# One-hot packs of a weighted graph sum: three products in one instruction, and a sort, weight transposes and first packs moved

### What does this kernel compute?

```python
edge_index = jnp.stack([src, dst])                     # 103,125 edges, 3,125 nodes, 128 features
x = _layernorm(x + _L0_gnn_ref(x, edge_index, ...))    # complex layer, 66 neighbours summed
x = _layernorm(x + _L1_gnn_ref(x, edge_index, ...))    # normalised sum over edges
x = _layernorm(x + _L2_gnn_ref(x, edge_index, ...))    # maximum over edges, then an ffn
x = _layernorm(x + _L3_gnn_ref(x, edge_index, edge_weight, W))

def _L2_gnn_ref(...):
    h = x @ W_in_w + W_in_b
    diff = h[src] - h[dst]
    max_diff = segment_max(diff, dst)                  # 0 where a node has no edge
    h = concatenate([h, max_diff], axis=-1) @ W_upd_w + W_upd_b
    h = h @ W_out_w + W_out_b
    x = layer_norm(x + h, ln1_g, ln1_b)
    f = gelu(x @ ffn1_w + ffn1_b) @ ffn2_w + ffn2_b    # 128 -> 512 -> 128
    return layer_norm(x + f, ln2_g, ln2_b)

def _L3_gnn_ref(...):
    out = x @ W                                        # here: x @ L3_W, the table "rows3"
    # self-loops of weight 1 are appended to row, col and ew
    degree = segment_sum(ew, row) + 1.0
    norm = degree[row] ** -0.5 * ew * degree[col] ** -0.5
    return segment_sum(out[col] * norm[:, None], row)
```

### Which lines change?

The three products of a pack become one instruction over 3 x 6 x 76 elements. For it the doubled weights lie pack by pack, so ScalarE writes them with five instructions per group of packs instead of one. The payload sort's stages are dealt out over 196 of the 204 chunks. The transposes of the first weight array go from behind the ffn to ahead of it, its split into parts goes ahead of VectorE's work on the ffn's results, and the first four packs are made ahead of the table `rows3`.

```diff
--- before.py
+++ after.py
@@ -80,7 +80,8 @@
 WORK = [3 if s >= 10 else 2 for _, s in STAGES]
 SORTED_FIRST = 20
 DONE = sum(WORK[:SORTED_FIRST])
-BETWEEN = [[j for j in range(SORTED_FIRST, len(STAGES)) if (sum(WORK[:j]) - DONE) * CHUNKS // (sum(WORK) - DONE) == c]
+FREE_CHUNKS = 8
+BETWEEN = [[j for j in range(SORTED_FIRST, len(STAGES)) if (sum(WORK[:j]) - DONE) * (CHUNKS - FREE_CHUNKS) // (sum(WORK) - DONE) == c]
            for c in range(CHUNKS)]
 NVEC = 23
 PAIR_JOBS = -(-T // 2)
@@ -270,7 +271,7 @@
         weights_stage = [sort_memory[:, a:a + MW] for a in (STAGE0_AT, STAGE1_AT)]
         assert 8192 + 2 * CHUNKS0 <= RC * T and STAGE0_AT >= STAGE1_AT + MW and STAGE0_AT >= 5 * SF
         assert KIND_AT[1] + 5 * HALF <= 6 * SF
-        doubled_weighted = [doubled_memory[:, i, :].rearrange("p (k c two) -> p k c two", k=5, two=2) for i in range(2)]
+        doubled_weighted = [doubled_memory[:, i, :].rearrange("p (n k c two) -> p n k c two", n=WP, k=5, two=2) for i in range(2)]
 
         WLOW, WCODE = PACK * P, PACK * CW
         WMEMORY = (WLOW + 4 * WCODE) // 2
@@ -301,8 +302,9 @@
         ajobs += [(k, g) for k in ("xT1", "xT2", "hT") for g in range(G)]
         ajobs += [("mdT", 0)] + [job for g in range(G) for job in ([("mdT", g + 1)] if g + 1 < G else []) + [("uT", g)]]
         ajobs += [("yT", g) for g in range(G)]
+        ajobs += [("w0", j) for j in range(-(-MT // 4))]
         ajobs += [("ffn1", g, c) for g in range(G) for c in range(FFN // P)]
-        ajobs += [(k, j) for k in ("w0", "w1") for j in range(-(-MT // 4))]
+        ajobs += [("w1", j) for j in range(-(-MT // 4))]
         ajobs += [("xT3", g) for g in range(G)]
         vjobs = [("firsts", 0)]
         vjobs += [(k, g) for k in ("real", "res0", "rows1", "agg1", "rows2") for g in range(G)]
@@ -977,6 +979,16 @@
                         .then_inc(a_ready, 1)
 
 
+            def turn_weights(name, source, landed_sem, landed_at):
+                pe.wait_ge(landed_sem, landed_at)
+                for j in range(-(-MT // 4)):
+                    b = a_bank((name, j))
+                    for t in range(4 * j, min(4 * j + 4, MT)):
+                        mm = pe.transpose(b[0:CE, (t % 4) * MP:(t % 4 + 1) * MP], source[0:MP, t * CE:(t + 1) * CE],
+                                          ident[0:MP, 0:MP])
+                    mm.then_inc(a_ready, 1)
+
+            turn_weights("w0", weights_stage[0], whole_weights_loaded, 16)
             pe.wait_ge(loaded["ffn"], 32)
             hidden(0)
             for g in range(G):
@@ -991,16 +1003,6 @@
                     mm = pe.matmul(o, ones[0:1, :], vrow[0:1, VROW["f2b"], :], start=False, stop=True)
                 mm.then_inc(v_ready, 1)
 
-            def turn_weights(name, source, landed_sem, landed_at):
-                pe.wait_ge(landed_sem, landed_at)
-                for j in range(-(-MT // 4)):
-                    b = a_bank((name, j))
-                    for t in range(4 * j, min(4 * j + 4, MT)):
-                        mm = pe.transpose(b[0:CE, (t % 4) * MP:(t % 4 + 1) * MP], source[0:MP, t * CE:(t + 1) * CE],
-                                          ident[0:MP, 0:MP])
-                    mm.then_inc(a_ready, 1)
-
-            turn_weights("w0", weights_stage[0], whole_weights_loaded, 16)
             turn_weights("w1", weights_stage[1], window_weights_landed, 16 * MT * CR)
 
             turn_tiles("xT3", x_tile, a_bank, a_ready, x_next, 2 * G)
@@ -1009,7 +1011,7 @@
             def weighted_build(n):
                 low, code, _ = wpacks[n % WRING]
                 pe.wait_ge(wlow_ready[n % WRING], n // WRING + 1)
-                pe.wait_ge(wcode_ready[n % WRING], 3 * (n // WRING) + 3)
+                pe.wait_ge(wcode_ready[n % WRING], n // WRING + 1)
                 if n >= CBANKS:
                     pe.wait_ge(wtaken, n - CBANKS + 1)
                 for c in range(PACK):
@@ -1252,13 +1254,24 @@
             act.wait_ge(degrees_ready, 2)
             act.activation(nv[:, DINV, :], nv[:, DINV, :], ACT.Sqrt).then_inc(roots_ready, 1)
             take_groups("yT", lambda g: T1[:, gcols(g)])
+            take_turned(("w0",), weights_turned[0:1])
             for s in range(SLOTS):
                 act.wait_ge(stored[s], ROUNDS * 16)
             for g in range(G):
                 for c in range(FFN // P):
                     take(("ffn1", g, c), hid[g % 2][:, c, 0:GW[g]], ACT.Gelu, GW[g], bias=col("f0", c))
-            take_turned(("w0",), weights_turned[0:1])
             take_turned(("w1",), weights_turned[1:2])
+            def double_weighted(q):
+                kind, g = divmod(q, WG)
+                a, n = g * WP * PACK, len(packs_of(q))
+                for k in range(5):
+                    act.activation(doubled_weighted[q % 2][0:CE, 0:n, k, :, :], of_chunks[kind][0:CE, k, a:a + n * PACK]
+                                   .rearrange("p (n c o) -> p n c o", c=PACK, o=1).to_broadcast((CE, n, PACK, 2)), ACT.Copy)\
+                        .then_inc(wdoubled_ready, 1)
+
+            act.wait_ge(turned_loaded, 64)
+            act.wait_ge(parts_ready, 1)
+            double_weighted(0)
             root_of_variance()
             root_of_variance()
             take_groups("xT3", lambda g: T1[:, gcols(g)])
@@ -1269,16 +1282,6 @@
                 act.wait_ge(wsums_ready, q + 1)
                 act.activation((T2, T3)[kind][:, a:a + width], bank[q % 2][:, 0:width], ACT.Copy).then_inc(wz_taken, 1)
 
-            def double_weighted(q):
-                kind, g = divmod(q, WG)
-                a, n = g * WP * PACK, len(packs_of(q)) * PACK
-                act.activation(doubled_weighted[q % 2][0:CE, :, 0:n, :], of_chunks[kind][0:CE, :, a:a + n]
-                               .rearrange("p k (c o) -> p k c o", o=1).to_broadcast((CE, 5, n, 2)), ACT.Copy)\
-                    .then_inc(wdoubled_ready, 1)
-
-            act.wait_ge(turned_loaded, 64)
-            act.wait_ge(parts_ready, 1)
-            double_weighted(0)
             act.wait_ge(parts_ready, 2)
             for q in range(2 * WG):
                 if q + 1 < 2 * WG:
@@ -1814,33 +1817,7 @@
             dve.wait_ge(roots_ready, 2)
             step(dve.reciprocal(nv[:, DINV, :], nv[:, DINV, :]))
             step(dve.tensor_tensor(nv[:, DINV, :], nv[:, DINV, :], nv[:, 2, :], ALU.mult))
-            take_add("f", R1, R2)
-            layer_norm(R1, R3, gain="ln2_g", shift="ln2_b", plus=X)
-            all_stats(R3)
-            layer_norm(R3, X, x_next)
-
-
-            take_table("rows3", nv[:, DINV, :])
-
-            def weighted_one_hots(q, n):
-                kind = q // WG
-                low, code, found = wpacks[n % WRING]
-                of_own = doubled_weighted[q % 2][0:CE]
-                at = (n - packs_of(q)[0]) * PACK
-                own = slice(at, at + PACK)
-                if n >= WRING:
-                    dve.wait_ge(wbuilt, n - WRING + 1)
-                dve.tensor_tensor(pairs(found), values(of_own[:, 1, own, :], CW), each(CW), ALU.is_equal).then_inc(dve_step, 1)
-                steps[0] += 1
-                dve.tensor_tensor(pairs(low), values(of_own[:, 0, own, :], P), each(P), ALU.is_equal)\
-                    .then_inc(wlow_ready[n % WRING], 1)
-                dve.wait_ge(dve_step, steps[0])
-                for k in range(3):
-                    dve.tensor_tensor(pairs(code[:, k, :, :]), pairs(found), values(of_own[:, 2 + k, own, :], CW), ALU.mult)\
-                        .then_inc(wcode_ready[n % WRING], 1)
-
-            dve.wait_ge(turned_loaded, 64)
-            for kind in range(2):
+            def split_weights(kind):
                 dve.wait_ge(a_taken, AJ[f"w{kind}", -(-MT // 4) - 1] + 1)
                 high, mid, low = (weight_parts[kind][0:CE, k, :] for k in range(3))
                 rest = weights_turned[kind][0:CE, :]
@@ -1848,10 +1825,41 @@
                 step(dve.tensor_tensor(rest, rest, high, ALU.subtract))
                 step(dve.tensor_copy(mid, rest))
                 dve.tensor_tensor(low, rest, mid, ALU.subtract).then_inc(parts_ready, 1)
+
+            split_weights(0)
+            take_add("f", R1, R2)
+            layer_norm(R1, R3, gain="ln2_g", shift="ln2_b", plus=X)
+            all_stats(R3)
+            layer_norm(R3, X, x_next)
+
+
+            def weighted_one_hots(q, n):
+                kind = q // WG
+                low, code, found = wpacks[n % WRING]
+                of_pack = doubled_weighted[q % 2][0:CE, n - packs_of(q)[0], :, :, :]
+                if n >= WRING:
+                    dve.wait_ge(wbuilt, n - WRING + 1)
+                dve.tensor_tensor(pairs(found), values(of_pack[:, 1, :, :], CW), each(CW), ALU.is_equal).then_inc(dve_step, 1)
+                steps[0] += 1
+                dve.tensor_tensor(pairs(low), values(of_pack[:, 0, :, :], P), each(P), ALU.is_equal)\
+                    .then_inc(wlow_ready[n % WRING], 1)
+                dve.wait_ge(dve_step, steps[0])
```

(16 more changed lines are left out.)

### Where does the old version spend its time?

How to read it: one execution, slowest core, us unless ns; L and a number is a source line. 1 busy time by engine, 2 the same in 40 slices (tenths; PEclk the granted TensorE clock), 3 DMA queues, 4 the chain that set the end, 5 groups by cost and what they waited for, 6 DMA issues and landing times.

```text
span 3124.3 us, 44132 instructions
## 1 busy us (share of the span) xinstructions
PE 1943.1 (62%) x15844; PEld 1413.8 (45%) x15844; DVE 2440.3 (78%) x4881; ACT 679.9 (22%) x1235; POOL 1262.7 (40%) x1042
## 2 busy tenths in 40 slices
PE   6400799999979763333333333333276699989992
PEld 5300455555546432332332333233245577778772
DVE  7999655243899848877888888888644999999995
ACT  3100444201027311111111111111022233334330
POOL 0000300330003017777777777777571000008993
PEclk9755799998889855555555555555568799999996
DMA  1000221132211015555555555455610000000001
GB/s 45 0 0 19 89 84 74 44 130 108 114 72 43 7 44 141 153 150 153 147 148 152 147 149 155 143 149 148 152 46 3 1 2 2 2 2 23 2 2 42
DMA packets 158413, 241.37 MB, mean 77 GB/s; under 512 B 68578, under 2 KB 85620, under 8 KB 155821
## 3 DMA queue, kind: packets, MB, share of 16 engines
q10 hardware_dynamic: 59328, 108.03, 10.9%
q0 software_dynamic: 32832, 60.12, 8.3%
q1 hardware_dynamic: 66093, 71.03, 6.8%
HBM read 154.90 MB, written 84.17 MB: 77 GB/s over the span
## 4 chain that ended last, share of the span: by engine, by line
DVE 30%; POOL 28%; PE 24%; issue 12%; DMA 5%; ACT 1%; POOLq 0%; SPq 0%; ACTq 0%; DVEq 0%
POOL shared L600 20%; POOL T L627 8%; PE bank L767 6%; DVE R L1839 6%; PE bank L886 4%; DVE sort_memory L1430 3%; PE bank L770 3%; DVE sort_memory L1431 3%; DVE R L1835 3%; DMA shared<-table,idx 2%; PE bank L743 2%; DVE R L1833 2%; DMA idx<-m_dram 2%; PE bank L683 1%; PE bank L685 1%
## 5 line engine op out<-in xcount | busy, mean ns | idle before, releaser
L600 POOL DMA_INDIRECT shared<-table,idx x816 | 823.9, 1010 | 408.9 <-issue 239.9
L850 PE MATMUL bank<-ident,shared 128*128 128x128 f32 x816 | 227.4, 434 | 680.1 <-DMA shared<-table,idx 680.1
L627 POOL DMA_INDIRECT T<-row_scan,last_row x50 | 277.3, 5547 | 758.5 <-DMA row_scan<-T 743.8
L850 PEld LDWEIGHTS bank<-ident,shared 128*128 128x128 f32 x816 | 145.8, 217 | 761.4 <-DMA shared<-table,idx 756.7
L1625 DVE TENSOR_TENSOR_SCAN shared<-shared,bank 128x512 f32<-128x512 f32 x204 | 261.1, 1280 | 190.9 <-PE bank L850 119.9
L1839 DVE TENSOR_TENSOR R<-R,doubled_memory 99x456 bf16<-99x456 bf16 x1050 | 402.9, 539 | 0.0
L1024 PE MATMUL bank<-shared,R 128*128 128x216 f32 (+1 forms) x1500 | 343.5, 359 | 0.0
L1197 ACT ACTIVATE shared<-bank 128x512 f32<-128x512 f32 x204 | 121.8, 597 | 962.8 <-PE bank L858 960.7
L1017 PE MATMUL bank<-R 99*128 99x75 bf16 x6300 | 282.2, 201 | 59.6 <-issue 32.6
L1017 PEld LDWEIGHTS bank<-R 99*128 99x128 bf16 x6300 | 253.5, 99 | 131.6 <-issue 109.5
L1290 ACT ACTIVATE shared<-bank 128x450 f32<-128x450 f32 x350 | 196.8, 563 | 358.7 <-PE bank L1017 358.6
(11 more groups left out here) (351 smaller groups left out, 2847.0 us busy)
## 6 DMA issues: line engine op xcount, KB each, us to landing
shared<-restart_max ACTq DMA_DIRECT2D x208, 256.0 KB, 3.6
scan<-shared ACTq DMA_DIRECT2D x204, 256.0 KB, 3.3
shared<-count_dram SPq DMA_DIRECT2D x10, 2812.5 KB, 9.8
count_dram<-shared SPq DMA_DIRECT2D x7, 2812.5 KB, 8.5
shared<-table,idx POOLq DMA_INDIRECT x816, 3.3
idx<-m_dram SPq DMA_DIRECT2D x204, 2.0 KB
T<-keep_rows SPq DMA_DIRECT2D x2, 1575.0 KB, 6.9
row_scan<-T SPq DMA_DIRECT2D x12, 256.0 KB, 3.1
```

The lines of the kernel that those rows point to most:

```text
L600: pool.indirect_dma_start(rows[:, s, j, :], None, table_dram, bass.IndirectOffsetOnAxis(ap=idx[s][:, j:j + 1], axis=0))\
L627: pool.indirect_dma_start(whole_rows[:, t, :], None, row_scan, bass.IndirectOffsetOnAxis(ap=last_row[:, t:t + 1], axis=0))\
L850: mm = pe.transpose(bank[s][:, j:512:4], rows[:, s, j, :], ident[:, :])
```

### How long did it take before?

| | before |
|---|---|
| time, median of 3 | 3126.37 us (3116.47 to 3126.82) |
| the profiled execution: time, span | 3126.14 us, 3124.3 us |
| busy over the span | VectorE 2440.3 us (78%), TensorE 1943.1 (62%), GpSimd 1262.7 (40%), ScalarE 679.9 (22%) |
| busy in the 40 us from 2700 to 2740 | VectorE 40.00 us, TensorE 37.15, ScalarE 14.82, TensorE clock 1.00 |
| busy in the 40 us from 2200 to 2240 | VectorE 25.77 us, GpSimd 22.40, TensorE 14.24, ScalarE 3.58, TensorE clock 0.50 |

### What was predicted before the run?

The prediction took VectorE to set the pace of the loop over 350 packs. It summed 40 + 6 + 3 - 1.5 to about 48 us, from 3126.4 to 3078 us, range 3052 to 3100.

### Did it help?

The kernel now needs 1.6% less time.

The changed kernel takes 3072.05 us (median of 4 runs, 3066.58 to 3079.59), the kernel before, on the same chips, 3121.72 us (4 runs, 3116.47 to 3126.82): a ratio of 0.9843, 95% interval 0.9811 to 0.9874, 49.7 us less.

A forecast was written before the change was run, and what follows sets the result against it.

The forecast's parts named there:

- Main cause: Loop over 350 packs: one product of 1,368 elements takes 0.79 us instead of 0.91, saving 42 us, counted as 40.
- The other side: Merged product in the pack loop runs at one element a cycle, 1.5 us, ending near 3320 us; slower given 0.05.
- Weights and first packs: Between ffn and pack loop: split and early packs save 6 us together, transposes ahead of the ffn cost 1.5.
- the split: Between table and first pack: one weight-array split moves into VectorE's idle time during the ffn, about 4 us saved.
- the transposes: Ahead of the ffn: three banks of transposes and their evictions add about 1.5 us on the path.
- the first packs: Ahead of the loop: packs made while TensorE prepares the table fill another 2 us of VectorE's time.
- The end of the sort: Before the last scan: the sort's last stage, directly ahead on the chain, ends earlier and gives back about 3 us.
- The end follows the loop: Kernel's end: first whole-row gather stays on GpSimd until VectorE's loop is nearly over, other 24 follow; end moves with loop.

### Why was the prediction right, and where its terms were off?

The forecast was 3078 us, and 3072.05 was measured, against 3121.72 before. The 6 us between them come mostly from the starting point: the forecast took its 48 us from 3126.4, which lies at the upper end of the runs of the kernel before (3114.12 to 3126.82). Where the time went is read from five points of each profile. The table has microseconds between them; each column is one profiled execution:

| stretch | before | single product alone | moved work alone, three products | moved work, two products | changed kernel |
|---|---|---|---|---|---|
| start to last scan of the max pass | 2242.3 | 2236.7 | 2236.5 | 2238.2 | 2239.4 |
| last scan to first ffn matmul | 93.0 | 94.6 | 96.1 | 96.9 | 93.4 |
| ffn to the fifth pack | 121.1 | 120.7 | 115.8 | 116.0 | 117.0 |
| fifth pack to the end of the first gather (end of the loop) | 594.1 | 548.8 | 594.2 | 571.7 | 549.0 |
| from there to the end | 73.7 | 73.4 | 73.4 | 73.4 | 73.4 |

**Main cause: right, and somewhat undersized.** The three products of a pack had held VectorE 0.91 us, one instruction over the same elements was priced at 0.79 us, and the loop was held to be bound by VectorE; 42 us in 350 packs, counted as 40. The loop became 45 us shorter (594.1 to 549.0), because every pack spares two instructions of 0.068 us each on an engine that hardly ever stands still there: 1.692 to 1.556 us a pack, the means over the loop. With the single product put in alone the kernel took 3077.01 us against 3120.73, and its loop 548.8 us; with three products put back into the changed kernel it took 3117.17 us and the loop 594.2; with two products 3094.58 us and 571.7, half-way. So the gain is neither of the moved work nor of the new layout of the doubled weights. The term was too small because 0.12 us a pack was forecast and 0.136 measured, 47 us in the 346 packs of the loop. The 2 us that the forecast took off for TensorE were sized well: VectorE's waits for it grew from 0.4 to 2.8 us, which leaves the 45 us. An instruction is priced here together with the semaphore increment that it carries; no run parts the two.

The Trainium skill, page "VectorE: DVE Perf Modes", section "The TRN2 errata", gives a VectorE instruction from SBUF to SBUF 58 cycles at 0.96 GHz plus its elements divided by the mode's factor. By that page two elements a cycle make estimates of 0.30 us for 456 elements, 0.46 for 768 and 0.77 for 1,368. The traces agree, with 0.31, 0.47 and 0.78 us from start to start. The page's 58 cycles make an estimate of 0.060 us an instruction; the runs show 0.068 for each one taken away, and the measurement decides.

**The other side did not come.** The fear was that the merged product, whose `found` repeats over the three parts and whose weights repeat over a code's columns, would run at one element a cycle, near 3320 us. It runs at the rate of the single ones: from 456 to 1,368 elements the start-to-start time grows from 0.31 to 0.78 us, 0.52 ns an element, as from 456 to 768 in the comparisons.

**Weights and first packs: the split and the transposes right, the first packs wrong.** One split in idle time was to save 4 us, packs ahead of the table another 2, and the first transposes ahead of the ffn to cost 1.5. Of the splits, 7.9 us stood ahead of the loop before and 3.9 do now, as forecast. Ahead of the ffn ten transposes stand between those of its input and the first ffn matmul, 1.75 us in the trace, so the cost was sized well. The stretch from the ffn to the fifth pack became 4.1 us shorter (5.3 with three products), which with the transposes leaves 2.4 to 3.6 us net of 4.5.

The early packs are the step that missed. They filled a wait of VectorE's of 1.56 us, in the first of these two rows of the kernel before, and the table ended with the start of the second:

```profile
2436.26 0.69 DVE L1607 TENSOR_TENSOR R<-bank,nv 128x512 f32<-128x512 f32 x1 [1.56 <-PE bank L683]
...
2441.79 0.71 DVE L1847 CAST sort_memory<-shared 99x1050 bf16<-99x1050 f32 x1
```

But the four packs took 6.2 us, and the table's matmuls wait for banks that VectorE frees only behind them. Behind that stand TensorE ran at half its clock. The windows view, changed kernel, ahead of and behind the end of that stand (the number behind GpSimd's is the granted clock):

```profile
2436.00:2439.40 3.40, 0.00 (x0) 0.00 (x0) 3.36 (x8) 0.00 (x0) 0.00 (x0) 0.75 0.00 0
2439.40:2442.00 2.60, 2.56 (x12) 2.60 (x13) 1.85 (x6) 0.00 (x0) 0.00 (x0) 0.50 0.00 0
```

and the same table's matmuls in the kernel before:

```profile
2435.00:2438.00 3.00, 3.00 (x29) 3.00 (x28) 1.52 (x5) 0.77 (x2) 0.00 (x0) 1.00 0.00 0
2438.00:2441.00 3.00, 2.85 (x26) 2.65 (x24) 2.57 (x7) 0.00 (x0) 0.00 (x0) 1.00 0.00 0
```

Before, TensorE went through the table at a granted clock of 1.00 (2.4 GHz); now it stood idle from 2436.0 to 2439.4 and went on at 0.50 (1.2 GHz). VectorE waited for it in three places, 2.3 us together. In the changed kernel:

```profile
2438.61 1.41 DVE L1610 TENSOR_TENSOR R<-bank,nv 128x512 f32<-128x512 f32 x2
...
2441.52 0.69 DVE L1610 TENSOR_TENSOR R<-bank,nv 128x512 f32<-128x512 f32 x1 [0.65 <-PE bank L685]
...
2443.22 0.69 DVE L1610 TENSOR_TENSOR R<-bank,nv 128x512 f32<-128x512 f32 x1 [0.89 <-PE bank L685]
...
2444.81 1.02 DVE L1610 TENSOR_TENSOR R<-bank,nv 128x512 f32<-128x512 f32 x2 [0.77 <-PE bank L685]
...
2445.87 0.70 DVE L1824 CAST sort_memory<-shared 99x1050 bf16<-99x1050 f32 x1
```

The table took VectorE 7.3 us (2438.61 to 2445.87) where it had taken 5.5 (2436.26 to 2441.79), and 6.5 us in the three other kernels with early packs. So of the 1.56 us that the packs filled, 0.9 to 1.7 were paid back at once: the forecast's 2 us became somewhere between a loss of 0.2 us and a gain of 0.6.

**The end of the sort: not shown.** The forecast gave 3 us to a sort that ends ahead of the last scan, as its last stage stood directly ahead of that scan on the chain. In that one profile it did: TensorE's chunk was ready at 2238.67 and the scan began at 2242.34, behind the stage. Here are those three rows of the kernel before:

```profile
2237.56 1.11 PE L850 MATMUL bank<-ident,shared 128*128 128x128 f32 x4 [5.05 <-DMA shared<-table,idx]
...
2241.01 1.30 DVE L1442 COPY_PREDICATED sort_memory<-above,sort_memory 128x512 f32<-128x512 uint8 x1
2242.34 1.28 DVE L1625 TENSOR_TENSOR_SCAN shared<-shared,bank 128x512 f32<-128x512 f32 x1
```

With the single product alone, which has the same old sort plan, the sort stage was done before TensorE was, and nothing was lost:

```profile
2235.10 1.31 DVE L1443 COPY_PREDICATED sort_memory<-above,sort_memory 128x512 f32<-128x512 uint8 x1
...
2235.45 1.11 PE L850 MATMUL bank<-ident,shared 128*128 128x128 f32 x4 [5.91 <-DMA shared<-table,idx]
...
2236.65 1.28 DVE L1626 TENSOR_TENSOR_SCAN shared<-shared,bank 128x512 f32<-128x512 f32 x1 [0.24 <-PE bank L850]
```

Over the profiles the last scan began at 2242.3 and 2236.7 us with the old plan, at 2236.5, 2238.2 and 2239.4 with the new one. One execution's profile made a chance delay of 3.7 us look like a fixed one. The denser sort cost nothing that can be seen either.

**The sum.** The moved work as a whole, forecast as 7.5 us, was worth 3.6 us by the run with three products (3117.17 against 3120.73, interval reaching zero) and 5.0 us by the difference between the changed kernel and the single product alone (3072.05 against 3077.01; four runs each, whose ranges overlap, taken beside different runs of the kernel before). Neither time tells it clearly from nothing; the traces show the 2.4 to 3.6 us above. The product's share was 45 us in the loop and 43.7 in the whole time, forecast as 40. The two errors nearly cancel, which is luck: 48 us forecast, 49.7 measured.

**The end follows the loop: right.** It was forecast that the first gather of whole rows would stay on GpSimd until the loop was over, and the end so move with it. It lasted 206 us, and the last stretch of the kernel is 73.4 to 73.7 us in every profile. When VectorE was made to stop once inside the loop, until all 25 gathers had landed, the gather ended 0.8 us after VectorE's last record, and the total stayed at 3071.17 us.

### What carries over to other kernels?

Where an engine never stands still, count its instructions and price each from start to start: joining several over the same elements gave 0.068 us for each one removed, 45 us over a loop of 350 packs, where the work moved around it gave 3.6 to 5.0 us, hardly told from nothing. A stage that ends last in one profile of a pass of gathers may do so by chance; look at a second profile before counting it. And ahead of filling an engine's wait with other work, see whom it keeps waiting: here four early packs filled a wait of 1.56 us, held back the banks of a table, and cost 0.9 to 1.7 us there.

### What was not expected of the hardware?

The length of a VectorE record is no measure of its cost: the same comparison over 768 elements is recorded with 0.55 us at the loop's start and 0.83 later in the kernel before, and with 0.54 in the changed one, while the next instruction starts 0.47 us after it each time.

An indirect gather on GpSimd, 0.94 us long otherwise, lasts 224 us before, 206 after, and 27 where VectorE is made to stop after 27 us: as long as VectorE issues two-input bf16 instructions without a gap. TensorE and ScalarE were still at work when that last one ended (a group of matmuls from 2813.43 to 2814.40, the gather's end at 2814.04), so it is VectorE that it waits for. The Trainium skill, page "SBUF — State Buffer", section "Who interferes with whom", says that a VectorE instruction with two inputs in SBUF contends with a GpSimd instruction that reads SBUF, and infers that `tensor_tensor` takes only the read side of what the two engines share. The gather reads its row numbers from SBUF, so the traces fit the first statement; which port holds it they don't show. In the max pass, where VectorE had gaps (busy 25.77 of 40 us from 2200 on), the same kind of gather had a median of 0.944 us and none was over 2 us.
